# A four-block vision kernel on eight cores: later loads, spread warm-up products, another order of the filter taps, and softplus as one ScalarE function

## The chip, the cores and the metric

The kernel runs as one program on the 8 cores of one Trainium2 chip. Two cores share one of the four images: each computes the whole chain for its image and stores 128 of the 256 output channels (the odd core gets the image turned by 180 degrees and the channels rolled by half). The metric is the device time of the slowest core in microseconds; before the change the median of three runs is 212.44 (211.82 to 213.04).

## The reference, cut to what matters

The input is (4, 256, 32, 32) in float32. Four blocks follow each other, each with a normalisation over groups of 8 channels ahead of it and its result added to the input:

```python
# block 0: attention with keys and values from a 2x2 strided convolution
q    = conv1x1(x, q_w)
x_ds = layernorm_over_channels(conv2x2_stride2(x, ds_w))
k, v = split(conv1x1(x_ds, kv_w))
out  = softmax(q.T @ k * scale) @ v          # 8 heads of 32, 1024 queries, 256 keys
# block 1: four groups of 64 channels, each a selective scan over the 1024 positions
xd, z = split(x @ in_proj_w.T);  z = silu(z)
u     = silu(conv3x3_depthwise(xd) + cb)     # read row by row or column by column
delta = softplus(dt_proj @ (x_proj @ u) + dt_b)
h     = exp(-exp(A_log) * delta) * h_prev + delta * u * B      # 1024 steps
y     = h * C + Ds * u
out   = (layernorm(y) * z) @ out_proj.T      # times a channel gate, sigmoid(fc2(relu(fc1(mean))))
# block 2: attention over channels (a 32 x 32 softmax per head)
# block 3: a sum of max-pools of width 1, 3, ..., 13, weighted per channel by a small network
```

## The kernel before, in words

Channels lie on the 128 partitions in two chunks (`cc` or `m` is 0 or 1), the 1024 positions along the free axis in two halves of 512. Every engine has its instruction list written out by hand, and the lists meet through step semaphores: `STEPS` (lines 36 to 104) names the results of an engine in a stage in order, an instruction that makes one adds 1 to the stage's semaphore, and a reader waits for the place of the name. So the order on each engine is fixed, and an instruction that waits holds all behind it on its engine. PSUM has eight banks, `BANK` says which product goes where, and `take` (line 1221) makes TensorE wait for the last readers of a bank.

Loads. SP issues everything at the start, in order (lines 309 to 318): the image in four parts, the small constants `FIRST`, then WQ, WDS (strided convolution), MAT, WKV, IPXD and the broadcast filter taps `cw`, and last SQUARE, LOW and WIDE (the weights of blocks 1 to 3 and of the attention's projection). Later SP copies the rounded queries into a stacked layout, QST (`queries`), and the rows of maxima (`maxima`); POOL issues the copies of the queries' low parts (`low_queries`, line 659).

Warm-up products. `busy(n, k)` (line 1229) makes n products of constants, 512 columns each in f16, into a bank that nobody reads. They stand where TensorE would be idle: 12 at the start, 8 after the first group sums, others ahead of later stages.

Preparation. Group sums, scales, the normalised image G0 (DVE), the strided convolution (TensorE, line 1326), its normalisation over channels (ACT and DVE, lines 397 to 406 and 791 to 801; line 797 scales by the inverse deviation and reads two SBUF tiles), the queries of chunk 0, and then the keys (line 1278). POOL meanwhile multiplies the taps into the block-1 input weights (WC, line 671), and only then, in its list, issues `low_queries(0)` and takes `low_keys(1)`. DVE rounds WC to WCH in f16 (line 781); POOL makes the rest WCL (line 698).

Attention. Four units of two heads by 512 queries. Scores go through three banks to DVE, which takes row maxima (line 817); the maxima are transposed, sent back as two rows of QST, and the shifted scores are computed again and go to ACT for the exponential (line 425). TensorE interleaves scores of one unit with the shifted scores of an earlier one, and with what is left of queries, keys and values (`run`, `after`, `spaced`, lines 1295 to 1311).

Block 1. ACT's functions sit in table sets; `table(n)` loads one by hand. After the normalisation, ACT loads the silu set, takes gates z of pair 0 (`gate(0)`), the two convolutions of pair 0 (`convolved`, line 502), the gates of pair 1, loads the exp and ln set, and makes softplus of pair 0 in three passes: a relu of 20 - v, an exp, an ln of one plus it; DVE adds the linear part (`delta`, line 940). Then `decay(0)`, the silu set again, the convolutions of pair 1, the exp and ln set, softplus and decay of pair 1. TensorE's order around it is gate(0), convolutions of pair 0, gate(1), fc1, v of pair 0, low convolution of pair 1, B of pair 0, convolution (1,0), fc2, convolution (1,1), C of pair 0, v and B of pair 1, then centring and variances. DVE runs the recurrence (line 958), one pair after the other.

Pooling. DVE makes the widening maxima one after the other; TensorE adds them up through scaled diagonals (line 1686), which ACT makes once the weights are known.

## Time and profile before

| | us |
|---|---|
| median of 3 runs | 212.44 (211.82 to 213.04) |
| the profiled execution's own time | 212.28 |
| its span, slowest core (5) | 210.4 |
| spans of the 8 cores | 206.8 to 210.4 |
| PE busy / DVE busy / ACT busy / POOL busy | 189.5 / 138.1 / 110.6 / 35.3 |
| share of the chain that ended last: PE / DVE / ACT / DMA | 62% / 18% / 12% / 3% |

The span runs from the first to the last instruction of the slowest core; the execution takes 1.9 us more. In the profile a matmul of float32 data shows as two instructions. PEclk is the clock that TensorE was granted, 1.00 being 2.4 GHz and 0.50 being 1.2 GHz; a mean between them tells how a stretch was split. The chain of waits goes back from the last instruction to what released each step. An entry such as `[2.39 <-DVE XDS L801]` is the idle time of the engine ahead of an instruction and what ended it. PE's busy time includes the warm-up products.

### The profile page before, as it was taken

How to read it: one execution, taken by the hardware profiler on the slowest of the kernel's cores; microseconds unless marked ns; L12 is line 12 of the kernel's file. 1: busy time of each engine (PE TensorE's matmuls, PEld its weight loads, DVE VectorE, ACT ScalarE, POOL GpSimd, SP SyncE). 2: the span in 40 equal slices, each digit the busy share in tenths (PEclk: the TensorE clock that was granted, in tenths of full speed). 3: DMA queues.
4: the chain of work that ended last, by engine and by line, in shares of the span. 5: the costliest groups of instructions: out<-in, count | busy, mean ns of one | idle time of the engine just before them, and what ended most of it. 6: DMA issues, size and time to landing. Idle time of an engine off the chain costs nothing.

```text
span 210.4 us, 2709 instructions; the slowest of 8 cores (206.8 to 210.4 us)
## 1 busy us (share of the span) xinstructions
PE 189.5 (90%) x969; PEld 91.7 (44%) x969; DVE 138.1 (66%) x267; ACT 110.6 (53%) x214; POOL 35.3 (17%) x27
## 2 busy tenths in 40 slices
PE   7299959999899999999999989799998986997793
PEld 2169535565323235445434432132435675643341
DVE  2541495899674434679953969946667726579994
ACT  2111514468588934459998995664950702045700
POOL 4000654479900300000000000003700000000000
PEclk9759979999999999999999999999999999999699
DMA  6998963041000000000000000000000000000002
GB/s 140 267 293 167 283 227 98 3 109 44 5 1 0 3 0 0 0 0 0 3 0 3 0 0 0 0 2 0 5 0 0 0 0 3 0 0 3 0 0 100
DMA packets 4042, 9.25 MB, mean 44 GB/s; under 512 B 893, under 2 KB 2173, under 8 KB 3646
## 3 DMA queue, kind: packets, MB, share of 16 engines
q1 hardware_dynamic: 3774, 8.56, 15.1%
q0 software_dynamic: 256, 0.52, 1.0%
q8 instruction: 8, 0.13, 0.2%
q14 instruction: 4, 0.03, 0.0%
HBM read 6.96 MB, written 0.52 MB: 36 GB/s over the span
## 4 chain that ended last, share of the span: by engine, by line
PE 62%; DVE 18%; ACT 12%; DMA 3%; issue 3%; SPq 1%; POOL 1%; DVEq 0%; POOLq 0%
PE PSB L1252 13%; PE PSB L1686 5%; PE PSB L1278 4%; PE PSB L1326 4%; PE PSB L1387 4%; PE PSB L1376 3%; DMA X<-in_x 3%; ACT BIG L502 3%; PE PSB L1610 3%; PE PSB L1361 3%; PE PSB L1403 2%; PE PSB L1234 2%; PE PSB L1488 2%; PE PSB L1562 2%; PE PSB L1545 2%
## 5 line engine op out<-in xcount | busy, mean ns | idle before, releaser
L1234 PE MATMUL PSB<-WARM 128*128 128x512 f16 x84 | 23.1, 427 | 1.5 <-DVE EPS L721 1.5
L817 DVE TENSOR_REDUCE NEGMAX<-PSB 128x2 f32<-128x512 f32 x32 | 20.2, 679 | 2.1 <-PE PSB L1361 1.9
L425 ACT ACTIVATE BIG<-PSB 128x512 f32<-128x512 f32 x32 | 17.3, 598 | 4.0 <-PE PSB L1376 3.8
L712 POOL MEMSET BIG<- 128x5780 f32 x1 | 4.9, 4914 | 72.1 <-PE PSB L1545 72.1
L1234 PEld LDWEIGHTS PSB<-WARM 128*128 128x128 f16 x84 | 8.8, 112 | 12.5 <-issue 5.0
L1361 PE MATMUL PSB<-KST,QST 96*128 96x256 f16 x64 | 11.6, 273 | 1.2 <-DVE NEGMAX L817 0.6
L1686 PE MATMUL PSB<-BIG,WDS 128*128 128x512 f32 x22 | 11.4, 681 | 1.1 <-ACT WDS L641 1.1
L1376 PE MATMUL PSB<-QST,KST 98*128 98x512 f16 x32 | 11.4, 383 | 0.6 <-ACT BIG L425 0.4
L1278 PE MATMUL PSB<-XDS,WK 128*96 128x256 f32 x32 | 9.3, 436 | 2.4 <-DVE XDS L801 2.4
L1361 PEld LDWEIGHTS PSB<-KST,QST 96*128 96x128 f16 x64 | 5.5, 97 | 9.4 <-DVE NEGMAX L817 4.7
L671 POOL TENSOR_TENSOR BIG<-IPXD,BIG 128x1152 f32<-128x1152 f32 x2 | 5.4, 2710 | 20.0 <-DMA BIG<-in_cw 20.0
L1488 PE MATMUL PSB<-QST,WCH 128*64 128x512 f16 x72 | 8.5, 385 | 0.0
L1534 PE MATMUL PSB<-BIG,MAT 64*64 64x512 f32 x16 | 7.5, 823 | 1.2 <-DVE BIG L969 1.2
L1387 PE MATMUL PSB<-BIG,VT 128*32 128x512 f32 x64 | 8.5, 601 | 0.0
L1326 PEld LDWEIGHTS PSB<-G,WDS 128*128 128x128 f32 x64 | 8.3, 208 | 0.4 <-DMA WDS<-in_wds 0.3
L1326 PE MATMUL PSB<-G,WDS 128*128 128x128 f32 x64 | 8.2, 290 | 0.0
L1278 PEld LDWEIGHTS PSB<-XDS,WK 128*96 128x96 f32 x32 | 5.8, 191 | 5.0 <-issue 3.2
L1686 PEld LDWEIGHTS PSB<-BIG,WDS 128*128 128x128 f32 x22 | 4.7, 215 | 7.5 <-issue 7.0
L1497 PE MATMUL PSB<-BIG,SQUARE 128*128 128x512 f32 x16 | 7.8, 612 | 0.0
L389 ACT ACTIVATE KST<-PSB,FIRST 96x256 f16<-96x256 f32 x8 | 3.3, 464 | 8.5 <-PE PSB L1278 8.5
L1267 PE MATMUL PSB<-G,WQ 128*128 128x512 f32 x16 | 7.8, 597 | 0.0
L502 ACT ACTIVATE BIG<-PSB,SQUARE 64x512 f32<-64x512 f32 x8 | 7.3, 910 | 0.4 <-PE PSB L1488 0.3
(256 smaller groups left out, 387.0 us busy)
## 6 DMA issues: line engine op xcount, KB each, us to landing
WIDE<-in_wide SPq DMA_DIRECT2D x1, 1536.0 KB
BIG<-in_cw SPq DMA_DIRECT2D x1, 1152.0 KB, 16.3
X<-in_x SPq DMA_DIRECT2D x4, 256.0 KB, 4.8
WDS<-in_wds SPq DMA_DIRECT2D x1, 1024.0 KB, 9.4
QST<-QH SPq DMA_DIRECT2D x16, 64.0 KB, 2.1
SQUARE<-in_square SPq DMA_DIRECT2D x1, 556.5 KB
WKV<-in_wkv SPq DMA_DIRECT2D x1, 512.0 KB, 11.1
QST<-QL POOLq DMA_DIRECT2D x8, 64.0 KB, 2.1
```

The source lines that it names most:

```text
L425: e.activation(PROB[:, 8 * u + n, :], bank(f"st{u}_{n}")[:, :], ACT.Exp).then_inc(*act_a.step(f"p{u}_{n}"))
L502: e.activation(in_scan_order(gi, U[:, cc, :], half), image(bank(f"xd{cc}_{gi}")[rows_, :]), ACT.Silu, bias=CBH[rows_, cc, gi:gi + 1]).then ...
L817: e.tensor_reduce(NEGMAX[:, u, 2 * n:2 * n + 2], bank(f"s{u}_{n}")[:, :].rearrange("p (t k) -> p t k", t=2), AX.X, ALU.max, negate=True).t ...
L1234: e.matmul(PSB[k][:, :], WARM[:, 0:P], WARM[:, :], start=True, stop=True)
L1252: mm = e.matmul(s[:, :], w(cc), src[:, cc, hs(half)], start=(cc == 0), stop=(cc == CC - 1))
L1278: mm = e.matmul(s[0:96, n * NK:(n + 1) * NK], WK3[:, cc, 2 * i + n].rearrange("p a d -> p (a d)"), XDS[:, cc, :], start=(cc == 0), stop=(c ...
L1326: mm = e.matmul(convolved[m][:, at:at + NK // 2], WDS[:, cc, n % 4, m * P:(m + 1) * P], image(G0[:, cc, :])[:, 16 * half + dy:16 * half + ...
L1361: mm = e.matmul(s[:, t * NK:(t + 1) * NK], QST[0:96, u % 2, h, at:at + P], KST[0:96, h, :], start=True, stop=True)
L1376: e.matmul(s[:, :], KST[0:98, h, kt * P:(kt + 1) * P], QST[0:98, u % 2, h, :], start=True, stop=True)\
L1387: mm = e.matmul(bank(f"pv{g}")[HD * j:HD * j + HD, :], VT[:, kt, 4 * (g // 2) + j, :], PROB[:, 8 * g + 4 * kt + j, :], start=(kt == 0), st ...
L1488: mm = e.matmul(bank(f"xd{cc}_{gi}")[64 * half:64 * half + 64, :], WCH[:, cc, gi, n, :], XS[gi][:, cc, dy + 16 * half:dy + 16 * half + 16, ...
L1686: e.matmul(bank(f"acc_{half}")[:, :], DG[:, k, :], inner(k, half), start=(k == 1), stop=(k == KPOOL - 2 + half))\
```

## The change

Five parts, in the order of the program.

Loads: SQUARE, LOW and the first of WIDE's six matrices are issued by SP only after the copies of the chunk-1 queries, ahead of the second unit's rows of maxima; the other five of WIDE after the last rows of maxima, with a semaphore of their own that TensorE waits for ahead of `fold1`.

Warm-up: 15 products more between the partial statistics at the start; the 8 after the group sums become 3 and, after the inverse deviation, 5; 2 new ones ahead of the keys; 4 new ones into bank 3 ahead of `gate(0)` in block 1 (the constant there was 0); 11 in place of 8 ahead of the last group sums; 4 + 1 in place of 5 and 2 + 2 + 1 in place of 4 in the pooling stage.

Order: `query(1, 0)` runs right behind the keys, ahead of the scores. POOL issues `low_queries(0)` first, then the taps of chunk 0, then `low_keys(1)`, then the taps of chunk 1. ACT, not DVE, rounds WC to WCH, behind its last keys.

Softplus: one activation per half reads v from PSUM with the bias dt_b and writes delta, under table set 24; the relu, exp and ln passes and DVE's `delta` go.

Block 1's order on ACT: softplus(0), decay(0), and only then gate(1) with the convolutions of pair 1; `decay(1)` ahead of `gate_exp`. DVE takes `gate_1p` and its reciprocal behind the second recurrence.

```diff
+            for dst, src in ((SQUARE, square), (LOW, low), (WIDE[:, 0], wide[:, 0])):
+                sp.dma_start(flat(dst), src).then_inc(late_loaded, 16)
             for u in range(1, 4):
                 maxima(u)
+            sp.dma_start(WIDE[:, 1:6], wide[:, 1:6]).then_inc(wide_loaded, 16)
...
             high_keys(2)
             high_keys(3)
+            for cc in range(CC):
+                e.wait_ge(*pool_s.at(f"wc{cc}"))
+                e.activation(WCH[:, cc], WC[:, cc], ACT.Copy).then_inc(*act_s.step(f"wch{cc}"))
...
             def softplus(cc):
                 for half in range(2):
                     e.wait_ge(*pe_b.at(f"v{cc}_{half}"))
-                    e.activation(PS[:, 2 * cc + 1, hs(half)], bank(f"v{cc}_{half}")[:, :], ACT.Relu, bias=B20[:, cc:cc + 1], scale=-1.0)\
...
+                    e.activation(PS[:, 2 * cc, hs(half)], bank(f"v{cc}_{half}")[:, :], ACT.Softplus, bias=col("dt_b", cc))\
+                     .then_inc(*act_b.step(f"delta{cc}_{half}"))
...
             gate(0)
             convolved(0, 0)
             convolved(0, 1)
-            gate(1)
+            table(SOFTPLUS_TABLE)
+            softplus(0)
             table(EXP_LN_TABLE)
-            softplus(0)
             decay(0)
             table(SILU_TABLE)
+            gate(1)
             convolved(1, 0)
             convolved(1, 1)
+            table(SOFTPLUS_TABLE)
+            softplus(1)
             table(EXP_LN_TABLE)
-            softplus(1)
+            decay(1)
             e.wait_ge(*dve_b.at("gate_in"))
             e.activation(GT[:, :], GT[:, :], ACT.Exp, scale=-1.0).then_inc(*act_b.step("gate_exp"))
-            decay(1)
...
             e.wait_ge(*dve_f.at("ql0_1"))
             low_queries(0)
+            e.wait_ge(taps_loaded, 32)
+            taps(0)
...
+            e.wait_ge(*pool_s.at("wc0"))
             low_keys(1)
+            e.wait_ge(*pool_f.at("kl1"))
+            taps(1)
...
-            delta(0)
             inputs(0)
             increments(0)
...
             inputs(1)
-            delta(1)
+            increments(1)
+            scan(1)
             e.wait_ge(*act_b.at("gate_exp"))
             e.tensor_scalar(GT[:, :], GT[:, :], 1.0, None, ALU.add).then_inc(*dve_b.step("gate_1p"))
-            increments(1)
             e.wait_ge(*dve_b.at("gate_1p"))
             e.reciprocal(GS[:, :], GT[:, :]).then_inc(*dve_b.step("gate"))
-            scan(1)
             summed(1)
...
             busy(WARM_START, BANK["warm"])
+            for part, n in (("00", 4), ("01", 8), ("10", 3)):
+                e.wait_ge(*dve_f.at(f"gn_st0_{part}"))
+                busy(n, BANK["warm"])
             e.wait_ge(first_loaded, 16)
             group_sums(0, pe_f, dve_f)
-            busy(WARM_FIRST, BANK["warm"])
+            busy(3, BANK["warm"])
+            e.wait_ge(*act_f.at("gn_rstd0"))
+            busy(5, BANK["warm"])
...
             e.wait_ge(*dve_s.at("wk1"))
+            e.wait_ge(*dve_f.at("w0_0"))
+            busy(2, BANK["warm"])
             e.wait_ge(*dve_f.at("n0_1"))
-            run(after(keys(0), keys(1)))
+            run(after(keys(0), keys(1), query(1, 0)))
...
-            run(after(scores(0), scores(1)), spaced(1, query(1, 0), query(1, 1), keys(2), keys(3)))
+            run(after(scores(0), scores(1)), spaced(1, query(1, 1), keys(2), keys(3)))
...
-            busy(WARM_LN1, 3)
+            e.wait_ge(*dve_c.at("n1_0_0"))
+            busy(4, 3)
             gate(0)
...
-            busy(WARM_SCORE, 3)
+            busy(2, 3)
+            e.wait_ge(*act_l.at("sc"))
+            busy(2, 3)
+            e.wait_ge(*act_l.at("sc"))
+            busy(1, 3)
```

## Rows read from the trace of the kernel before

**Rows 1.** Stretches of core 5: length, busy per engine (instructions), clock, DMA.

```profile
13.40:16.00 2.60, 2.60 (x17) 2.59 (x16) 0.41 (x1) 0.00 (x0) 0.00 (x0) 0.67 1.06 296
16.00:19.00 3.00, 3.00 (x29) 3.00 (x28) 0.70 (x3) 0.00 (x0) 0.00 (x0) 1.00 0.89 178
98.00:102.00 4.00, 4.00 (x43) 1.59 (x44) 3.80 (x5) 3.95 (x6) 0.00 (x0) 1.00 0.01 4
195.80:199.00 3.20, 3.20 (x4) 1.27 (x5) 3.10 (x4) 3.08 (x9) 0.00 (x0) 0.53 0.00 0
```

**Rows 2.** Chain of waits of core 5: start, us, what.

```profile
13.62 7.97 PE PSB L1326 x64
25.22 3.24 DVE XDS L797 x2
195.79 11.42 PE PSB L1686 x22
```

**Rows 3.** DMA issues of the page (KB each, us to landing); one issue on SP's timeline.

```profile
BIG<-in_cw SPq DMA_DIRECT2D x1, 1152.0 KB, 16.3
...
WDS<-in_wds SPq DMA_DIRECT2D x1, 1024.0 KB, 9.4
QST<-QH SPq DMA_DIRECT2D x16, 64.0 KB, 2.1
...
3.54 0.43 SPq L315 DMA_DIRECT2D WDS<-in_wds  x1
```

**Rows 4.** Timeline of core 5, POOL: start, us, what, idle before.

```profile
22.68 5.50 POOL L671 TENSOR_TENSOR BIG<-IPXD,BIG 128x1152 f32<-128x1152 f32 x2 [19.96 <-DMA BIG<-in_cw]
30.61 2.72 POOL L662 DMA_DIRECT2D QST<-QL  x4 [2.44 <-DVE QL L775]
36.17 1.15 POOL L679 TENSOR_TENSOR KST<-PSUM,KST 32x512 f16<-32x512 f32 x1 [2.84 <-ACT PSUM L392]
48.58 4.81 POOL L698 TENSOR_TENSOR WCL<-BIG,WCH 64x1152 f16<-64x1152 f32 x2
```

**Rows 5.** Timeline of core 6, DVE and PE ahead of the scores.

```profile
25.02 0.88 DVE L797 SCALAR_TENSOR_TENSOR XDS<-XDS,FIRST,VAR 128x256 f32<-128x256 f32 x2 [0.36 <-ACT VAR L406]
...
26.57 3.67 PE L1278 MATMUL PSB<-XDS,WK 128*96 128x256 f32 x16
31.38 0.38 PE L1361 MATMUL PSB<-KST,QST 96*128 96x256 f16 x2 [1.15 <-DMA QST<-QL]
```

**Rows 6.** Timeline of core 5, PE: preparation, start of shifted scores, block 1.

```profile
29.14 5.17 PE L1278 MATMUL PSB<-XDS,WK 128*96 128x256 f32 x16 [2.39 <-DVE XDS L801]
46.03 0.38 PE L1376 MATMUL PSB<-QST,KST 98*128 98x512 f16 x1
54.10 0.38 PE L1376 MATMUL PSB<-QST,KST 98*128 98x512 f16 x1
117.11 2.18 PE L1488 MATMUL PSB<-QST,WCH 128*64 128x512 f16 x18
121.80 1.98 PE L1497 MATMUL PSB<-BIG,WD 128*128 128x512 f32 x4 [0.60 <-ACT BIG L502]
134.17 3.63 PE L1534 MATMUL PSB<-BIG,MAT 64*64 64x512 f32 x8 [1.15 <-DVE BIG L969]
```

**Rows 7.** Timeline of core 5, DVE: maxima and the last instruction.

```profile
42.19 4.85 DVE L817 TENSOR_REDUCE NEGMAX<-PSB 128x2 f32<-128x512 f32 x8
48.16 5.16 DVE L817 TENSOR_REDUCE NEGMAX<-PSB 128x2 f32<-128x512 f32 x8
207.24 0.69 DVE L1216 TENSOR_TENSOR OA<-OA,PSB 128x512 f32<-128x512 f32 x1 [0.60 <-PE PSB L1686]
```

**Rows 8.** Timeline of core 5, ACT: block 1.

```profile
106.17 2.29 ACT L502 ACTIVATE BIG<-PSB,SQUARE 64x512 f32<-64x512 f32 x2 [0.28 <-PE PSB L1488]
109.59 1.28 ACT L352 ACT_TABLE_LOAD   x1
110.89 1.27 ACT L510 ACTIVATE BIG<-PSB,B 128x512 f32<-128x512 f32 x2
```

More of the change, by code:

```diff
@@ L77 @@
     "dve_setup":
-        "warm eps5 eps1 eps wk0 wk1 b20 wch0 wch1 pb0 pb1 wd wp10 wp11 w2s w2m w2v0 w2v1 wpc0 wpc1 w2q w2k",
+        "warm eps5 eps wk0 wk1 pb0 pb1 wd wp10 wp11 w2s w2m w2v0 w2v1 wpc0 wpc1 w2q w2k",
     "dve_prep":
@@ L89 @@
     "dve_scan":
[3 rows of a table removed]
+        "gap gap1 hm1 ub0_0 ub0_1 dbu0 gate_in scan0 hc0_0 hc0_1 y0 ub1_0 ub1_1 dbu1 scan1 hc1_0 hc1_1 gate_1p gate y1 gs "
+        "yn0_0 yz0_0 yn0_1 yz0_1 xm0_0 yn1_0 yz1_0 yn1_1 yz1_1 xm0_1 xm1_0 xm1_1 var2_0 var2_1 r2_0_0 r2_1_0 x2_0_0 "
+        "r2_0_1 x2_1_0 r2_1_1 x2_0_1 x2_1_1",
     "dve_chan":
@@ L277, in program @@
         x_loaded = [sem(f"x_loaded_{n}") for n in range(2 * CC)]
-        first_loaded, mats_loaded, query_loaded, down_loaded, kv_loaded, late_loaded, taps_loaded = (
-            sem(f"{n}_loaded") for n in ("first", "mats", "query", "down", "kv", "late", "taps"))
+        first_loaded, mats_loaded, query_loaded, down_loaded, kv_loaded, late_loaded, taps_loaded, wide_loaded = (
+            sem(f"{n}_loaded") for n in ("first", "mats", "query", "down", "kv", "late", "taps", "wide"))
         stacked = [sem(f"queries_stacked_{h}") for h in range(HEADS)]
@@ L663, in low_queries, with taps @@
                      .then_inc(low_stacked[4 * m + j], 16)
-            e.wait_ge(taps_loaded, 32)
-            for cc in range(CC):
+            def taps(cc):
                 e.wait_ge(*pool_s.at(f"wc{cc - 1}" if cc else "ones"))
@@ L804, in _ @@
                 low_queries(half)
-            for cc in range(CC):
-                high_taps(cc)
             def low_keys(h):
@@ L934, in _ @@
                 e.tensor_tensor(w[:, :, :], w[:, :, :], off, ALU.subtract).then_inc(*dve_s.step(label))
-            def delta(cc):
-                for half in range(2):
-                    e.wait_ge(*act_b.at(f"lv{cc}_{half}"))
-                    e.scalar_tensor_tensor(out=PS[:, 2 * cc, hs(half)], in0=bank(f"v{cc}_{half}")[:, :], scalar=col("dt_b", cc),
-                                           in1=PS[:, 2 * cc + 1, hs(half)], op0=ALU.add, op1=ALU.max).then_inc(*dve_b.step(f"delta{cc}_{half}"))
             def inputs(cc):
```

58 lines of the change are left out of this document (22 added, 36 removed), and 3 rows, old and new, of the table STEPS.

## The prediction

> **What bounds the kernel now.** I read the page's head first: the slowest of eight cores took 210.4 us, the quickest 206.8 (the table above has both), so what makes one core slower than another is part of the time. The chain of waits runs through TensorE for 62% and through DVE and ACT for the rest; I went through the timelines of the stages that the change touches, on core 5 (slowest) and core 6 (quickest).
>
> Preparation, to the first shifted scores at 46.03 [rows 6]. TensorE's granted clock is 0.67 on average from 13.4 to 16 us and 1.00 after [rows 1]: the strided convolution begins at 1.2 GHz, and its 64 instructions take 7.97 us [rows 2], where 29 of them take 3.00 at 2.4 GHz [rows 1]. DVE's scaling (line 797) takes 3.24 us for two instructions on core 5 [rows 2] and 0.88 on core 6 [rows 5]. On core 5 POOL multiplies the taps from 22.68 to 28.2 [rows 4], over it; on core 6 the taps had arrived sooner. TensorE waits 2.39 us for that and then makes the keys in 5.17 [rows 6], against 3.67 on core 6 [rows 5].
>
> Attention after that repeats the same pattern on both cores. Block 1 is a relay of ACT, TensorE and DVE. TensorE has no idle time from 98 to 102 [rows 1]. In the pooling stage the clock is 0.53 over 195.8 to 199 [rows 1], the 22 instructions take 11.42 us [rows 2], and the last DVE sum sits 0.60 us idle for them [rows 7].
>
> **Part 1: preparation.** WDS lands 9.4 us after its issue at 3.54, at 12.9 [rows 3]. The 15 extra products follow the image parts as they come, and the 5 behind the inverse deviation lie in time in which TensorE waited; they free the convolution to start at 13.0 in place of 13.62, and, if they hold the clock, at 3.00 / 29 = 0.103 us each [rows 1], 6.6 to 6.8 us for 64. It ends at 19.8 in place of 21.6: 1.7 us. The bounds are 0 (the clock falls all the same) and 1.8.
>
> POOL now issues `low_queries(0)` ahead of the taps, so line 797 runs free: 3.24 - 0.88 = 2.36 us on core 5, nothing on core 6. The normalised keys' input is ready at 29.0 - 1.7 - 2.4 = 24.9; TensorE ends its queries at 26.7 - 1.7 = 25.0 and the 2 warm-up products (512 columns at 2.4 GHz, 0.21 each) at 25.5, so here they cost 0.4 and keep the clock. Keys of 3.6 us [rows 5] end at 29.1; `query(1, 0)`, moved ahead, adds 1.7, and scores begin at 30.8 in place of 34.2. On core 6 they waited 1.15 us for the copies of low queries [rows 5]; issued from 26.6 on at 2.72 / 4 each and landing 2.1 later [rows 3, 4] the first is there at 29.4.
>
> Scores are then DVE's: 16 maxima at 4.85 / 8 to 5.16 / 8 = 0.61 to 0.65 us [rows 7], with two small copies about 10.9 us from 31.1, to 42.0; before they ended at 42.19 + 4.85 = 47.0. TensorE has one query less to fit in between. Shifted scores begin at about 41.9 in place of 46.03, **4.1 us sooner**.
>
> What could hold it: POOL. Copies from 26.6 to 29.3, taps of chunk 0 in 5.50 / 2 = 2.75 to 32.0, `low_keys(1)` in 1.15 [rows 4] to 33.2, just when scores of that head come up (33.3). Taps of chunk 1 to 35.9, then two low queries, copies and `low_keys(2)`, about 41, with the third unit due at 41.6. The slack is half a microsecond; a loss of 0.5 is possible, and I leave it in the range. ACT rounds the taps behind its last keys: by its 1.27 / 2 for 512 columns [rows 8], 1152 columns cost at most 1.43, two 2.9, and end near 42.5, half a microsecond behind the first shifted scores; before, ACT was late by about as much with its key copies.
>
> Loads: SP is through with the chunk-1 queries at about 43 and issues 0.56 + 0.26 + 0.26 = 1.07 MB ahead of the second unit's maxima. At 296 GB/s [rows 1] these take 3.6 us, to 47.5, and the rows of maxima land at about 48.5. The second unit's shifted scores began at 54.10 [rows 6], now at 50.0: hidden, with 1.5 us left. The 1.3 MB behind the last maxima have some 20 us. From here to block 1 TensorE is full and the 4.1 carry over. What was saved by ending DVE's rounding of the taps lay in idle time: nothing.
>
> **Part 2: block 1.** Four products stand ahead of `gate(0)` where TensorE has no idle time [rows 1] and their wait is long over: 4 x 0.21 = 0.85 us lost. The last long convolution activation of pair 0 ends at 108.46 [rows 8], now (on the old scale) at 109.3. ACT then runs load 1.28, softplus 1.27 (the price of its relu passes [rows 8], 512 columns from PSUM with a bias; bounds below), load 1.28, decay 1.15, load 1.28, gates 1.1, and is free at 116.8, where it was at 118.0. But it doesn't get work: convolution (1,1) ended on TensorE at 119.2 [rows 6], now at 120.05, and its activations take 2.29 [rows 8], to 122.35. TensorE began v of pair 1 at 121.80 [rows 6]; now 122.4. The whole saving of the first pair is lost, and 0.6 more.
>
> Second pair: softplus ends at 125.1, load and decay at 127.6. DVE is later than that: B of pair 1 comes 4.35 us behind v's start, 126.2 at its last half multiplied 126.9, increments 128.1, recurrence 2.3, products with C 1.3, the two gate instructions now ahead of the sum 0.25, sum 1.3: 133.2. TensorE's own queue, from v on, took 134.17 - 1.15 - 121.80 = 11.2 us [rows 6], so it is free at 133.6. Centring of pair 1 starts there and not at 134.17: **0.55 us sooner**. Softplus has no row. Below, it could cost half its relu price; that gains nothing, since DVE and TensorE end last. Above, it may cost as much as the old way from the first relu at 110.89 to the last step ahead of the decay, 5.0 us a pair by estimate, 3.7 more. ACT would be free at 120.5 and start the long activations of pair 1 1.9 us later, and the second pair's decay would end 3.2 behind DVE's increments: 4.6 us in all. I take 1.27, the nearest row in form.
>
> ACT_TABLE_LOAD is 1.28 us and the next activation starts 0.02 behind it [rows 8]; two more such loads are in the sum. The Trainium skill (ScalarE: Activation LUTs, What ACT_TABLE_LOAD costs) prices every switch to another set at about 2.66 us, a drain of 1.38 included. These rows don't show the drain; by the page, three switches of 1.38 more in the first pair and two in the second would turn block 1 from a gain of 0.5 to a loss of about 3.6.
>
> **Part 3: the end.** The products ahead of the last scores grow from 9 to 10 and stand closer together. The clock may hold; then 22 instructions take 22 x 1024 / 2400 = 9.4 us and DVE's last sum follows at once: 0.60 [rows 7]. It can't give more, as DVE's own maxima end last. Bounds 0 and 0.65; I take 0.5. The three more ahead of the group sums fill idle time of 0.4 and cost at most 0.2.
>
> **Sum.** 4.1 + 0.55 + 0.5 = 5.1 us of the profiled execution's 212.28, 1.9 of which lie outside the span: 207.2. The median of the runs is 0.16 above it; 207.3.
>
> **Rivals.**
> A, the clock falls at the start and at the end in spite of the spread products: there are still gaps of 0.4 to 0.8 us up to 13.0. Then 1.7 and 0.5 don't come: 207.3 + 2.2 = 209.5. For it: TensorE fell on all cores there with 8 products; against: the idle time from 6.0 to 9.6 is filled.
> B, POOL holds DVE back in the maxima. The taps now run between 29.3 and 35.9, beside them. If two instructions of 2.75 block DVE as line 797 was blocked, 5.5 us of a DVE-bound stretch go: 212.8. Against: 8 maxima took 5.16 beside POOL's 4.81 us of line 698 and 4.85 beside less [rows 4, 7]. The Trainium skill (SBUF — State Buffer, SBUF: two separate sides) says that only a DVE instruction with two SBUF inputs or in a two-port mode meets the lock; the maxima read PSUM, and the rows agree.
> C, the slower side: the second unit's maxima queue behind the late loads. In the loading phase transfers behind others took 9.4 us (WDS) and 16.3 us (the taps) to land [rows 3]. Issued at 45.1, the rows would be there at 54.5 or 61.4: a stall of 4.5 or 11.4 us at 50.0, and 211.8 or 218.7. It decides for slower from a landing 11.1 us behind the issue. Against: copies of queries issued at 27.6, with loads running, landed in 2.1 [rows 3].
> D, a switch to or from softplus's set costs more than its load, say as much again, 1.28. The first pair is free at 119.4, still ahead of convolution (1,1). In the second, the decay ends at 130.2, 2.1 behind DVE, 1.7 of it beyond TensorE's queue: 209.0. The rows of four loads in front of other sets speak against it. (By the page cited above a drain of that kind exists.)
> E, the attention stretch gives too: the query's 1.7 us that TensorE no longer fits in count beside the 4.1, as DVE's maxima are quicker than TensorE there: 205.6.
>
> **Numbers.** Forecast 0.62, A 0.17, B 0.03, C 0.06, D 0.05, E 0.07. No change is within 0.5% (1.06 us), which is about what a measurement of this kernel can tell. Faster: forecast, A, D and E, 0.91; same: B and the short end of C, 0.05; slower: the long end of C, 0.04. The range takes in A, D and E and leaves out B, C and the upper end of softplus (211.9): 205.4 to 210.4. The step I am least sure of is the carry of the 4.1 through attention, where TensorE and DVE share the load.
>
> **What would show it.** Clock 1.00 over 13 to 16 and line 797 at 0.88 on every core; keys in 3.6 us; shifted scores near 42; no wait for the maxima's rows at 50; the softplus activation at 0.64; TensorE idle before v of pair 1 as ACT waits for convolution (1,1); the last sum without idle time. Wrong would be a first shifted score later than 44, a stall in front of the second unit, or a gap behind a table load.

## The result, and the profile after

The changed kernel takes 215.25 us (median of 20 runs), the kernel before 213.03 beside it; the ratio is 1.010 (95% interval 1.0078 to 1.0123). It is about 1% slower, where 207.3 us were predicted. The profiled execution took 213.56 us, 211.5 of which are its span on core 7; the eight spans run from 208.4 to 211.5 (before: 206.8 to 210.4). In the diffs and fences below, line numbers are those of each kernel's own text. On some of the chips used below, groups of cores ran stretches at a granted clock of 0.81, whatever the kernel, which adds 2 to 20 us to the slowest core; where one die stayed free of them, the spans of its cores are compared (median of the four, then median over the executions), and it is called the undisturbed die.

The head of the profile page, first of the kernel before (core 5), then of the kernel after (core 7): the granted clock in 40 slices of 5.3 us.

```profile
PEclk9759979999999999999999999999999999999699
```

```profile
PEclk9999999997699999999999999999999999999999
```

The clock's digits have lost the dips at the start and near the end and have a new one in slices 10 and 11, about 48 to 58 us. TensorE's timeline of the same core shows what lies ahead of it (columns: start, us, what, idle time before it and what ended that):

```profile
13.35 7.46 PE L1313 MATMUL PSB<-G,WDS 128*128 128x128 f32 x64 [0.55 <-DMA WDS<-in_wds]
...
26.24 3.62 PE L1265 MATMUL PSB<-XDS,WK 128*96 128x256 f32 x16
...
42.41 0.38 PE L1365 MATMUL PSB<-QST,KST 98*128 98x512 f16 x1
...
48.48 0.39 PE L1350 MATMUL PSB<-KST,QST 96*128 96x256 f16 x2
52.90 0.61 PE L1365 MATMUL PSB<-QST,KST 98*128 98x512 f16 x1 [4.03 <-DMA QST<-ML]
53.44 1.94 PE L1376 MATMUL PSB<-BIG,VT 128*32 128x512 f32 x8
...
57.95 1.06 PE L1376 MATMUL PSB<-BIG,VT 128*32 128x512 f32 x8
...
77.41 1.98 PE L1234 MATMUL PSB<-OA,WIDE 128*128 128x512 f32 x4
```

The preparation is quicker: the convolution takes 7.46 us for 7.97 [rows 2] (6.6 to 6.8 were expected), the keys 3.62 for 5.17, and the first shifted scores begin at 42.41 in place of 46.03 [rows 6]. That is 3.6 us sooner than on the slowest core of before, but that core was an exception: over the eight cores they began at 41.94 to 46.03 before (mean 43.8) and begin at 41.26 to 42.69 now (mean 42.1), 1.7 us sooner. Then TensorE waits 4.03 us in front of the second unit's first shifted scores, for ML, one of the two rows of maxima. Behind the wait the eight weighted products take 1.94 us, and 1.06 four microseconds later. The windows give the clock beside it (length, busy time and instructions of PE, PEld, DVE, ACT and POOL, clock, DMA share, GB/s):

```profile
46.00:50.00 4.00, 2.47 (x14) 0.92 (x12) 3.70 (x7) 3.28 (x7) 3.65 (x3) 1.00 0.87 209
50.00:52.00 2.00, 0.00 (x0) 0.00 (x0) 0.00 (x0) 0.00 (x0) 2.00 (x1) 0.53 0.50 131
52.00:54.00 2.00, 1.10 (x5) 0.30 (x9) 0.00 (x0) 0.46 (x1) 1.86 (x1) 0.50 0.00 1
54.00:57.00 3.00, 3.00 (x15) 0.87 (x7) 0.80 (x3) 0.55 (x2) 0.00 (x0) 0.51 0.00 0
57.00:60.00 3.00, 2.83 (x18) 0.87 (x17) 2.17 (x5) 1.78 (x4) 0.00 (x0) 1.00 0.02 3
```

PE, DVE and ACT all do nothing from 50 to 52 us, so the wait is on the path, and from 50 to 57 us the clock is at its lower level of 1.2 GHz. What the rows of maxima waited for is on SP's timeline (start, us, what):

```profile
44.15 0.58 SPq L337 DMA_DIRECT2D SQUARE<-in_square  x1
44.77 0.51 SPq L337 DMA_DIRECT2D LOW<-in_low  x1
45.32 0.37 SPq L337 DMA_DIRECT2D WIDE<-in_wide  x1
45.74 0.58 SPq L329 DMA_DIRECT2D QST<-MH  x1
46.36 0.66 SPq L329 DMA_DIRECT2D QST<-ML  x1
```

Their landing is in the DMA issues of 43 to 50 us on the same core (count, KB each, us from issue to landing):

```profile
QST<-MH SPq DMA_DIRECT2D x1, 4.0 KB, 5.9
QST<-ML SPq DMA_DIRECT2D x1, 4.0 KB, 6.5
```

Two rows of 4 KB, issued right behind 1.07 MB on the same queue, land 5.9 and 6.5 us later. All eight cores have the wait (1.61 to 4.03 us), and on all eight ML lands 4.6 to 6.5 us behind its issue; on the kernel before, the medians of these rows were 1.7. From the first shifted scores to the first output product (42.41 to 77.41) core 7 takes 35.0 us; all eight cores of before took 29.51 or 29.52 (core 5: 46.03 to 75.54), the same as a core without a wait whose clock is 1.00 there in any variant below. The stall with what follows it thus costs core 7 5.49 us: 4.03 idle, and 1.46 more at the lower clock. Over the eight cores the stretch is 3.84 to 5.49 us longer than 29.51.

On cores 1 and 4 not all of that is the stall's: there the clock falls at the first shifted scores already, 8 us ahead of the wait. The windows of core 4, whose first shifted score starts at 42.04, and below them core 5 of before ahead of its own (46.03):

```profile
40.00:42.00 2.00, 1.15 (x8) 0.43 (x7) 2.00 (x4) 1.98 (x4) 1.94 (x4) 1.00 0.55 127
42.00:44.00 2.00, 2.00 (x8) 1.42 (x7) 1.32 (x3) 1.55 (x2) 1.91 (x3) 0.58 0.71 167
```

```profile
44.00:46.00 2.00, 1.89 (x13) 1.30 (x12) 2.00 (x5) 0.92 (x4) 1.48 (x2) 1.00 0.59 131
```

Ahead of that place TensorE is busy for 1.15 of 2 us with the new order and was for 1.89 with the old one, in which keys stood between the last scores; now queries and keys are through sooner, and TensorE waits for DVE's maxima. What it costs is told with the run with the old end.

Block 1 on core 7, TensorE's timeline:

```profile
99.92 1.03 PE L1216 MATMUL PSB<-WARM 128*128 128x512 f16 x4
...
124.42 1.98 PE L1487 MATMUL PSB<-BIG,WD 128*128 128x512 f32 x4 [0.49 <-ACT BIG L504]
...
135.57 2.77 PE L1525 MATMUL PSB<-BIG,MAT 64*64 64x512 f32 x7
```

And ACT's:

```profile
111.22 1.28 ACT L351 ACT_TABLE_LOAD   x1
112.52 1.47 ACT L511 ACTIVATE BIG<-PSB,FIRST 128x512 f32<-128x512 f32 x2
114.00 1.28 ACT L351 ACT_TABLE_LOAD   x1
...
122.06 2.31 ACT L504 ACTIVATE BIG<-PSB,SQUARE 64x512 f32<-64x512 f32 x2 [1.24 <-PE PSB L1478]
```

Two softplus activations take 1.47 us, where 1.27 was assumed, and each table load 1.28, with the next activation at once. ACT is 1.24 us idle for convolution (1,1), so the first pair's saving goes, as predicted. The four products ahead of `gate(0)` show as they were priced: v of pair 0 comes 33.9 us behind the first output product on all eight cores and came 33.0 behind it before. The centring starts with no idle time ahead of it (1.15 before, [rows 6]): its distance from the first output product is 58.16 us for 58.63.

The end, TensorE's last group and DVE's:

```profile
197.21 9.98 PE L1683 MATMUL PSB<-BIG,WDS 128*128 128x512 f32 x22 [0.85 <-ACT WDS L638]
```

```profile
207.37 1.28 DVE L1198 TENSOR_TENSOR OA<-OA,PSB 128x512 f32<-128x512 f32 x2
```

The 22 products take 9.98 us for 11.42 [rows 2], and DVE's last sum has no idle time ahead of it any more [rows 7].

### The profile page after: what moved, and what is told of

The parts are those of the page before. It is cut to its first block, busy times and chain, and to the rows that moved or that the text cites. A ratio compares the mean times of both kernels' runs of the same rounds, so it can differ in the third digit from the quotient of the medians.

```text
span 211.5 us, 2751 instructions; the slowest of 8 cores (208.4 to 211.5 us)
## 1 busy us (share of the span) xinstructions
PE 192.1 (91%) x994; PEld 91.3 (43%) x994; DVE 131.8 (62%) x259; ACT 110.8 (52%) x212; POOL 34.8 (16%) x27
## 4 chain that ended last, share of the span: by engine, by line
PE 65%; DVE 18%; DMA 8%; ACT 3%; issue 2%; SPq 1%; DVEq 0%
PE PSB L1234 13%; DMA WDS<-in_wds 5%; PE PSB L1487 4%; PE PSB L1376 4%; PE PSB L1478 4%; DVE NEGMAX L807 4%; PE PSB L1313 4%; PE PSB L1525 3%; DMA QST<-ML 3%; DVE BIG L1151 3%; PE PSB L1265 3%; PE PSB L1254 3%; PE PSB L1601 3%; PE PSB L1365 3%; DVE BIG L1158 2%; PE PSB L1392 2%
## 5 line engine op out<-in xcount | busy, mean ns | idle before, releaser
L1216 PE MATMUL PSB<-WARM 128*128 128x512 f16 x109 | 27.9, 402 | 2.4 <-DVE EPS L721 1.5
L1216 PEld LDWEIGHTS PSB<-WARM 128*128 128x128 f16 x109 | 10.8, 105 | 16.8 <-issue 4.5
L1683 PE MATMUL PSB<-BIG,WDS 128*128 128x512 f32 x22 | 10.0, 599 | 0.9 <-ACT WDS L638 0.9
L1376 PE MATMUL PSB<-BIG,VT 128*32 128x512 f32 x64 | 9.3, 659 | 0.0
L659 POOL DMA_DIRECT2D QST<-QL x8 | 4.5, 560 | 25.4 <-DVE QL L775 25.1
L1365 PEld LDWEIGHTS PSB<-QST,KST 98*128 98x128 f16 x32 | 2.9, 103 | 12.3 <-DMA QST<-ML 4.3
L1313 PE MATMUL PSB<-G,WDS 128*128 128x128 f32 x64 | 7.5, 275 | 0.6 <-DMA WDS<-in_wds 0.6
L1265 PE MATMUL PSB<-XDS,WK 128*96 128x256 f32 x32 | 7.7, 379 | 0.0
L1313 PEld LDWEIGHTS PSB<-G,WDS 128*128 128x128 f32 x64 | 7.3, 188 | 1.0 <-DMA WDS<-in_wds 1.0
L1234 PE MATMUL PSB<-BIG,WIDE 128*128 128x512 f32 x16 | 7.3, 599 | 0.0
```

Of the source, the lines that this page charges most:

```text
L1216: e.matmul(PSB[k][:, :], WARM[:, 0:P], WARM[:, :], start=True, stop=True)
L1234: mm = e.matmul(s[:, :], w(cc), src[:, cc, hs(half)], start=(cc == 0), stop=(cc == CC - 1))
L1265: mm = e.matmul(s[0:96, n * NK:(n + 1) * NK], WK3[:, cc, 2 * i + n].rearrange("p a d -> p (a d)"), XDS[:, cc, :], start=(cc == 0), stop=(c ...
L1313: mm = e.matmul(convolved[m][:, at:at + NK // 2], WDS[:, cc, n % 4, m * P:(m + 1) * P], image(G0[:, cc, :])[:, 16 * half + dy:16 * half + ...
L1365: e.matmul(s[:, :], KST[0:98, h, kt * P:(kt + 1) * P], QST[0:98, u % 2, h, :], start=True, stop=True)\
L1376: mm = e.matmul(bank(f"pv{g}")[HD * j:HD * j + HD, :], VT[:, kt, 4 * (g // 2) + j, :], PROB[:, 8 * g + 4 * kt + j, :], start=(kt == 0), st ...
```

## The experiments

**The late loads early.**

```diff
             sp.dma_start(BIG[:, 8192:...], cw.partition_broadcast(P)).then_inc(taps_loaded, 16)
+            for dst, src in ((SQUARE, square), (LOW, low), (WIDE[:, 0], wide[:, 0])):
+                sp.dma_start(flat(dst), src).then_inc(late_loaded, 16)
...
             queries(1, (1, 2, 3))
-            for dst, src in ((SQUARE, square), (LOW, low), (WIDE[:, 0], wide[:, 0])):
-                sp.dma_start(flat(dst), src).then_inc(late_loaded, 16)
```

> The changed kernel with SQUARE, LOW and WIDE[:, 0] issued right behind the taps (as before); WIDE[:, 1:6] stays behind the last maxima. Theory (the late loads hold back the second unit's rows of maxima: a stall of 1.6 to 4.0 us and a stretch at 1.2 GHz behind it): the rows land about 2 us behind their issue, no core waits more than 0.5 us in front of the second unit's shifted scores, no clock dip over 50 to 57, and the kernel takes 4.5 to 6 us less than the changed one: 207 to 209 us, 0.973 to 0.983 of the kernel before. Rival (something else is slow: softplus and its table loads, the warm-up products, the rounding on ACT): the stall goes or stays, but the time falls by under 2 us, to a ratio of 1.0 to 1.01. A third: the early loads delay the taps or the first loads again, as in the kernel before, so that line 790 or the convolution gets slower and 1 to 2 us of the gain are lost.

The stall is gone on all cores. But the time was 213.4 us: from 167 us on, most cores of this chip had a clock of 0.81. The kernel before took 233.35 beside it, as its cores were at 0.81 nearly throughout on this chip, so the ratio (0.914) says nothing of the change. The windows of the slowest core, core 2 (PE's busy time, clock, DMA share, GB/s):

```profile
40.00:80.00 40.00, 37.75 (x220) 1.00 0.17 51
...
168.00:192.00 24.00, 22.42 (x170) 0.81 0.00 1
```

A core of another execution that stayed at 0.999 had a span of 205.0. So the kernel was put on two other chips, first beside the changed one:

> The variant with SQUARE, LOW and WIDE[:, 0] issued right behind the taps, once more, as the base for the other three on this chip. Theory: no stall ahead of the second unit; 207 to 209 us where the clock stays at 1.00, about 213 where it stands at 0.81 from 167 us on. Rival: the time is that of the changed kernel within 1 us on either clock.

> The changed kernel itself once more, beside the next three on one chip. In the first set of runs the variant with early loads had lost its stall, but TensorE's granted clock stood at 0.81 on most cores from 167 us to the end, a level that the changed kernel did not show in its own profile. Theory (the level belongs to the chip and to how steadily TensorE works, not to the place of the loads): beside the variants on one chip, the changed kernel shows 0.81 too, in the last stages, and is 4 to 6 us slower than the variant with early loads. Rival (the stall of 2 to 4 us keeps the clock from falling to 0.81 later, so that it costs nothing in the end): the changed kernel stays at 1.00 over 167 to 208 while the variant falls, and the two times are within 1 us.

On the undisturbed die the spans were 205.9 us for the variant, 210.8 for the changed kernel and 208.2 for the kernel before (an execution of 1058 us of the changed kernel and one of 229.8 of the kernel before are left out): the three loads' place is worth 4.9 us, and the theory holds. On the other die, at 0.81 to 0.95 over 16 to 48 us, they were 210.4, 215.3 and 210.2. On the undisturbed die both have a clock of 1.00 from 64 to 200 us (core 0), so the rival (the stall pays itself back in clock) falls.

> The variant with early loads, once more, as the base of the next three. Theory: cores of an undisturbed die at 205.4 to 206.5 us of span, and where both dies are undisturbed 207.5 to 208.5 us in all, 0.975 to 0.98 of the kernel before; on a chip on which one die falls to 0.81 in stretches, the same as the kernel before within 1 us. Rival (one die in two falls to 0.81 because of the variant): it does so on every chip.

Here neither die had long stretches at 0.81: 210.26 us, the kernel before 212.21, ratio 0.990 (0.987 to 0.993). The stall's place on core 7 of this variant, TensorE:

```profile
48.37 0.38 PE L1350 MATMUL PSB<-KST,QST 96*128 96x256 f16 x2
48.72 0.38 PE L1365 MATMUL PSB<-QST,KST 98*128 98x512 f16 x1
49.03 1.07 PE L1376 MATMUL PSB<-BIG,VT 128*32 128x512 f32 x8
```

Its row of maxima, on SP's timeline and in the DMA issues of 43 to 50 us:

```profile
45.14 0.89 SPq L331 DMA_DIRECT2D QST<-ML  x1
```

```profile
QST<-ML SPq DMA_DIRECT2D x1, 4.0 KB, 2.2
```

ML lands 2.2 us behind its issue, at 47.3, and is wanted at 48.72: the slack without any load ahead of it is 1.4 us. The time is 2 us less than before, and not the 4 to 5 expected; the execution with the trace took 209.02, with spans of 205.8 to 206.9, and in each of the other five some core was at 207.8 us or more.

**The loads one place back.** The same three lines behind `maxima(1)`, ahead of `maxima(2)`.

> The changed kernel with the three late loads moved one place back on SP's queue: behind maxima(1), ahead of maxima(2). Theory: the second unit's rows land in 2 us and its stall goes; the third unit's rows are issued some 5 us later, when most of the 1.07 MB has moved, so at most a short wait (under 1 us) is seen there; 4 to 6 us less than the changed kernel. Rival (it is not the queue's order): no gain, or the same stall of 2 to 4 us one unit later.

213.69 us on the chip of the first variant (213.4), with the same 0.81 late. No core waits for a row of maxima, of the second unit or of a later one, and ML lands 1.7 to 2.6 us behind its issue (medians): core 0 has 29.51 us from its first shifted scores (42.17) to its first output product (71.68). So it isn't that the loads run in this stage, but that the second unit's rows stand behind them.

**Only the loads late.** The kernel before, with the loads at their new place, the rest of WIDE behind the last maxima, and the wait for it.

> The kernel before with nothing changed but the place of the late loads (SQUARE, LOW, WIDE[:, 0] behind the queries of chunk 1, WIDE[:, 1:6] behind the last maxima). Theory: the same wait for the rows of the second unit, 2 to 4 us, with the clock at 1.2 GHz behind it: 3 to 5.5 us slower than the kernel before, ratio 1.014 to 1.026. Its DVE maxima end later (47 us), so the loads may start later too, but the rows behind them wait as long. Rival (the loads only hurt because the rest of the change had moved the second unit forward): under 1 us slower. What could offset: taps landing sooner, as nothing but the first loads is then with them, so DVE's line 797 falls from 3.2 to 0.9 us on the slow cores, a gain of up to 2.4.

The first time nearly all executions of both kernels had cores at 0.81 nearly throughout, and no time is read from it. The second time:

> The kernel before with only the place of the late loads changed, once more, as the first time no undisturbed run of the kernel before stood beside it. Theory: TensorE waits 1.5 to 4 us for the rows of maxima of the second unit and falls to 1.2 GHz behind that; compared on the cores of an undisturbed die it is 3 to 5.5 us slower than the kernel before. Rival: under 1 us slower, as the taps land sooner without the loads behind them and DVE's line 797 falls from 3.2 to 0.9 us.

Ratio 1.021 (1.016 to 1.026): this edit alone makes the kernel before 4.6 us slower (218.03 for 213.44, medians of all executions), and on the undisturbed die 4.7 (212.6 for 207.9). TensorE of core 5:

```profile
48.89 0.38 PE L1362 MATMUL PSB<-KST,QST 96*128 96x256 f16 x2
52.17 0.61 PE L1377 MATMUL PSB<-QST,KST 98*128 98x512 f16 x1 [2.90 <-DMA QST<-ML]
52.71 1.94 PE L1388 MATMUL PSB<-BIG,VT 128*32 128x512 f32 x8
```

It is the same picture: the wait, and 1.94 us for eight products behind it. From the first shifted scores (42.82) to the first output product (78.45) this core takes 35.63 us. The rest of the change isn't needed for the stall.

The offset that was expected came too, so that 4.6 is what is left over. Without the other loads behind them the taps land 12.8 and 13.4 us behind their issue (cores 5 and 4; 15.4 on core 4 of the kernel before on this chip), POOL is through with them sooner, and DVE's scaling by the inverse deviation (line 798 here) takes 0.88 us on seven cores and 1.35 on one, with POOL's order as it was. On the kernel before, line 797 took 2.88 to 3.78 us on five of eight cores of this chip.

**A quarter of the bytes late.** SQUARE and LOW early, WIDE[:, 0] left in place.

> The changed kernel with SQUARE and LOW issued early and only WIDE[:, 0], 0.26 MB, left ahead of the second unit's rows of maxima. Theory (the rows wait for the bytes ahead of them): with a quarter of the 1.07 MB the rows land 1.5 to 2.5 us later than undisturbed ones, 3 to 4.5 us behind their issue, and TensorE waits under 1 us; 4 to 5 us less than the changed kernel. Rival (it is any large transfer on the queue, or the issue itself, not its bytes): the rows still take 5 us and more, and the stall of 2 to 4 us stays.

Undisturbed die 206.0 us, the kernel before 207.9. Only cores 4 and 7 wait for ML, 0.25 and 0.63 us. It lands 2.1 us (core 5) to 4.0 us (core 7) behind its issue, where core 7 of the variant above had 2.2 with nothing ahead. So 0.26 MB costs up to 1.8 us, and the 1.07 MB 2.4 to 4.3 by its 4.6 to 6.5 on the cores of the kernel after: the delay grows with the bytes, and this one nearly fits under the slack.

**The four products ahead of gate(0).**

```diff
-            e.wait_ge(*dve_c.at("n1_0_0"))
-            busy(4, 3)
             gate(0)
```

> The changed kernel with early loads, and without the wait and the four warm-up products ahead of gate(0). Theory: TensorE has no idle time there, so the four products of 0.21 us lie on the path: 0.85 us less than the variant with early loads. Rival: they cover a gap; without them the clock falls in block 1 and the time is the same or up to 1 us longer.

> Early loads and no warm-up products ahead of gate(0): the version that should beat both. Theory: on an undisturbed die 205.1 us of span (206.0 of the variant with early loads, less 0.85), some 3 us under the kernel before and 6 under the changed one; over all cores 0.975 to 0.985 of the kernel before where no die is disturbed. Rival (without them the clock falls in block 1): the same as with them, or more.

> The variant with early loads and without the four warm-up products ahead of gate(0). Theory: 0.85 us less than with them on undisturbed cores, with block 1 otherwise the same. Rival: within 0.3 us of it.

212.66 us on the first chip (variant with them: 213.4). On the second an undisturbed die of 205.2 us, the kernel before 207.9. On the third 209.64 us (with them 210.26), ratio 0.988 (0.985 to 0.992). The differences of 0.6 and 0.7 us in the time lie within the spread of the executions (209.02 to 210.58 with the products, 209.41 to 210.91 without); the traces settle it: v of pair 0 comes 33.05 us behind the first output product on all cores at full clock, 33.9 with the products, and the clock stays at 1.00 through block 1. They cost 0.85 us and save nothing. This version has the lowest time of those tried, and beats both kernels.

**Block 1 as before.** Early loads; softplus by Relu, Exp and Ln, `delta` on DVE, ACT's and DVE's order as before, the four products kept.

> The variant with early loads, with block 1 as before but for the four warm-up products: softplus by Relu, Exp, Ln and DVE's delta, ACT's gates of the second pair ahead of the table load, DVE's gate instructions ahead of the recurrence. Theory (Part 2 of the prediction: the first pair's saving is lost to convolution (1,1), the second pair gives 1.4): 1.0 to 1.8 us slower than the variant with early loads, with centring of pair 1 that much later behind the end of block 0. Rival (softplus with two more table loads costs more than it saves): 0 to 2 us faster.

Undisturbed die 207.1 us, for 205.9: the new softplus and orders together are worth 1.2; no run parts the two. Its TensorE (core 0), beside that of the variant with early loads (core 0):

```profile
130.83 1.92 PE L1542 MATMUL PSB<-BIG,MAT 64*64 64x512 f32 x5 [1.15 <-DVE BIG L968]
```

```profile
129.61 2.77 PE L1525 MATMUL PSB<-BIG,MAT 64*64 64x512 f32 x7
```

From the first output product (71.30 and 71.45) that is 59.53 and 58.16 us, a difference of 1.37.

**The start as before.** Early loads; 12 products and 8 behind the group sums, none ahead of the keys.

> The variant with early loads, with the warm-up products of the start as before (12, then 8 behind the group sums; none ahead of the keys). Theory 1 (they hold the clock at 2.4 GHz in the convolution, worth 1.7 us, and no more): 1.0 to 2.2 us slower than the variant with early loads. Theory 2: in the first set of runs every execution of the kernel before fell to 0.81 from 24 us on, and none of the variants with the new start did before 167 us; if the step of all cores from 1.2 to 2.4 GHz in the convolution sets it off, this kernel takes 228 to 234 us on such a chip. Rival: the start has nothing to do with it, and this kernel shows 0.81 only from 167 us on, like the variant.

Undisturbed die 207.0 us, for 205.9. The windows of core 0 (PE busy, clock, DMA share, GB/s) with the old start, and then with the new one:

```profile
8.00:16.00 8.00, 5.74 (x20) 0.62 1.00 305
```

```profile
8.00:16.00 8.00, 6.81 (x44) 1.00 1.04 327
```

The keys begin at 27.84 and 25.84 on these cores, and at 25.95 to 27.26 and 25.66 to 26.55 on the other three of the die: with the old start the convolution takes 7.90 to 8.61 us on three cores and 7.47 on one, with the new one 7.46 or 7.47 on all. Theory 1 holds. Theory 2 falls, as far as this chip can tell: both kernels have the 0.81 on one die at 16 to 48 us.

**The first of POOL's two multiplications as before.** The second stays behind `low_keys(1)`, so this is half of the old order.

> The variant with early loads, with POOL's first tap multiplication ahead of the low queries' copies, as before. Theory: where the taps arrive before DVE's line 790 is through, DVE is blocked and the keys begin 1 to 2.4 us later; on the slowest core that is 1 to 2 us of the end time, on the others under 0.5. Rival (the copies of low queries are late anyway, or the taps multiplied early help the later stages): under 0.3 us on every core.

209.9 us, for 210.26, ratio 0.988 (0.985 to 0.992): no slower. The blocking is seen: on core 1, where the taps arrive at 22.18, DVE's line 790 takes 1.9 us, and on core 0, where they arrive at 19.33, 0.9 (DVE's groups of 18 to 32 us of both: busy us, mean ns of one, idle time before):

```profile
L790 DVE SCALAR_TENSOR_TENSOR XDS<-XDS,FIRST,VAR 128x256 f32<-128x256 f32 x2 | 1.9, 980 | 0.4 <-ACT VAR L405 0.4
```

```profile
L790 DVE SCALAR_TENSOR_TENSOR XDS<-XDS,FIRST,VAR 128x256 f32<-128x256 f32 x2 | 0.9, 483 | 0.4 <-ACT VAR L405 0.4
```

It is 1.0 us at most, on three of eight cores, with one multiplication of 2.6 us there in place of the two of 5.5 [rows 4]. And at this length it is hardly on the path: TensorE's keys begin on core 1 at 26.06 with no idle time ahead of them, behind the two products at 25.54; on core 4 they wait 0.24. These three have spans of 205.5 to 206.1; the slowest, core 7 with 207.8, had line 790 at 0.9 and a clock of 0.83 from 20 to 36 us. So the run doesn't test the whole of the old order, in which the block lasts up to three times as long. The traces of before and after do show that whole:

```profile
24.45 3.46 DVE L797 SCALAR_TENSOR_TENSOR XDS<-XDS,FIRST,VAR 128x256 f32<-128x256 f32 x2 [0.36 <-ACT VAR L406]
```

```profile
28.58 3.67 PE L1278 MATMUL PSB<-XDS,WK 128*96 128x256 f32 x16 [2.61 <-DVE XDS L801]
```

This is core 2 of before. Four of its eight cores had it, cores 1, 2, 5 and 7, with line 797 at 1.96 to 3.46 us and TensorE waiting 1.11 to 2.61 for it; on the kernel after it is 0.88 on all eight. The change brought the taps sooner (loads) and moved POOL's work back (order) at once; either alone takes most of the block away, as the run with only the loads late shows on one side and the variant with early loads and POOL's new order on the other (0.88 on all cores).

These two windows of 20 to 36 us, cores 5 and 6, one die of the same execution (PE's busy time, clock, DMA share, GB/s), show how the level of 0.81 comes:

```profile
20.00:36.00 16.00, 16.00 (x71) 1.00 0.31 79
```

```profile
20.00:36.00 16.00, 16.00 (x52) 0.82 0.30 76
```

Cores 6 and 7 are at 0.82 and 0.83 there, cores 4 and 5 at 1.00.

**The end as before.**

> The variant with early loads, with the warm-up products of the end as before (8, 5 and 4). Theory: the clock falls to about 0.5 in the first 3 us of the last 22 scores, which take 11.3 to 11.4 us for 9.98, but DVE's maxima end last by a little: 0.4 to 0.7 us slower on undisturbed cores. Rival: the clock falls nowhere and the time is the same within 0.2 us.

210.32 us, for 210.26: no difference in the time. On core 4, with the old products, the clock does not fall:

```profile
191.73 9.98 PE L1677 MATMUL PSB<-BIG,WDS 128*128 128x512 f32 x22 [1.06 <-ACT WDS L638]
```

On core 1 of the same execution it does (0.67 over 192 to 196). On five of the eight cores the 22 products take 11.11 to 12.76 us, and on three 9.98 or 9.99. In the variant with early loads it is one core of eight (11.34; the others 9.97 or 9.98), on the kernel after one too (core 1, 11.32), and on the kernel before all eight (10.40 to 12.66). So the clock falls as the theory had it on five cores, and the new products prevent that on nearly every core; the 0.4 to 0.7 us that it was to be worth don't show in the time of the slowest.

The two slowest cores of this execution, 1 and 2 (208.2 and 208.0), have another loss, which the old end has nothing to do with: the clock falls at the first shifted scores, as on cores 1 and 4 of the kernel after, and the stretch to the first output product takes 31.18 and 31.19 us, 1.67 more than 29.51.

**The kernel before, for its own trace.**

> The kernel before, for its own trace on the chip of the next three. Theory (a die can fall to 0.81 in stretches whatever the kernel): where a die is disturbed, its cores show 0.81 to 0.95 over 16 to 48 us here too, and spans 2 to 20 us longer than the other die's. Rival (only kernels with the new start do): this one stays at 1.00 on all cores but for the dips in the convolution (10 to 16 us) and the pooling stage (195 to 200 us).

The theory holds. Cores 0 to 3 have a clock of 0.81 in stretches between 20 and 28 us, as core 3 shows, and spans of 208.0 to 212.0; cores 4 to 7 have 207.7 to 209.2.

```profile
20.00:28.00 8.00, 8.00 (x28) 0.81 0.58 203
```

## Why the prediction was wrong

The step that failed is the paragraph **Loads** of Part 1. It gave the 1.07 MB 3.6 us and had the second unit's rows land at 48.5, wanted at 50.0, "hidden, with 1.5 us left". Four of its numbers were off. The loads are issued from 44.15 on and not from 43. They don't move at the 296 GB/s of the loading phase [rows 1]: the windows have 209 GB/s over 46 to 50 us and 131 over 50 to 52, 1.1 MB in some 6 us. Only 1.0 us was allowed for the rows behind the last byte, where such rows took 1.7 us from issue to landing on the kernel before. Together, from the first load's issue to the landing of ML (46.36 + 6.49 = 52.85) it is 8.7 us. And the second unit's shifted scores were wanted at 48.87 (52.90 less 4.03), not 50.0, as the wrong row had been taken for them. Each unit has eight; on core 5 of before the ninth, 6.42 us behind the first, is this one, and not the one at 54.10 of [rows 6]:

```profile
52.45 0.38 PE L1376 MATMUL PSB<-QST,KST 98*128 98x512 f16 x1
```

With that row, and 4.1 us sooner, the rows would have been wanted at 48.35: by the prediction's own landing time the slack was nothing, not 1.5 us. It came to -4.0.

This was rival C, at a chance of 0.06, with a stall of 4.5 and a total of 211.8 us. Its mechanism, rows that queue behind the late loads, is right. That its size is so near the 4.03 of core 7 is luck: it had the rows land 9.4 us behind their issue (6.5 measured) and wanted them 1.1 us too late. Its price lacked the clock, which is at 1.2 GHz behind the wait and costs core 7 1.5 us more, and it called the change slower only from a landing 11.1 us behind the issue, as it set the stall against a gain of 5.1 that most cores don't have. The argument against it (copies of queries landed in 2.1 us with loads running) was weak: those loads had been issued some 20 us ahead of the copies, and these 1 to 2 us ahead of the rows.

Without the stall the prediction would still have been 3 us too low (210.26 and 212.21 on one chip, -2.0, where -5.1 was forecast). The sum was made for core 5 alone, and Part 1's 4.1 us are what that core had to gain. There they came, and more: its first shifted scores went from 46.03 to 41.26. Over all eight cores the mean gain is 1.7, and the slowest core of the kernel after is another. Added up for the mean core, by estimate, 1.7 and 0.5 for block 1 and 0.6 for the end (0.7 on seven of eight cores) make 2.8; the undisturbed die gave 2.3. Point by point:

- Start: 1.7 us expected, 1.1 on the undisturbed die by the run with the old start. On core 5 the convolution ends at 19.73, where 19.8 was forecast, but by two errors that cancel: it starts at 12.27 and not 13.0, and takes 7.46 us and not 6.6 to 6.8. The 0.103 us an instruction that [rows 1] seemed to give was too little; at full clock it is 7.46 / 64 = 0.117 on every core.
- POOL's order and line 797: 2.4 us were entered, with "nothing on core 6". The block was on four of the eight cores of before, so it was part of what made the slowest one slow. It is gone on all cores of the kernel after, by two causes of which the prediction names one: POOL's order, and the taps that land sooner as no other loads run beside them. What the whole of the block is worth in the time stays open, as the run with the old order put one of the two multiplications back.
- Carry through attention: right for a core at full clock, which needs 29.51 us from the first shifted scores to the first output product, before and after. But "TensorE has one query less to fit in between" was put at nothing, and it seems to have a price. With the old order TensorE was busy for 1.88 or 1.89 of the 2 us ahead of the first shifted scores on 24 cores of three traces, and the clock was 1.00 behind them on all. With the new one it was busy for 1.00 to 1.39 on the cores at full clock, and the clock fell to its lower level there on 9 of the 112 cores of fourteen traces. Where no wait came on top of it, that cost 1.67 us, and in two executions the two slowest cores were such ones. The prediction has it neither as a cost nor as a rival. That the emptier stretch is what lets the clock fall is not shown by a run of its own; the traces show only that the two go together.
- Part 2: -0.55 expected, -0.47 measured on core 7 (58.16 for 58.63); by experiment 1.2 to 1.37 from the softplus and orders (1.4 expected, 0.55 + 0.85), and 0.85 lost to the four products, as expected. Softplus at 0.73 us was within its bounds, and rival D (a dearer table switch) did not come: the next activation starts at once behind each load of 1.28 us. The Trainium skill (ScalarE: Activation LUTs, What ACT_TABLE_LOAD costs) would add a drain of 1.38 to each; by its price block 1 would have lost 3.6 us, and the trace doesn't agree.
- Part 3: 0.5 expected. The profile after shows 0.70 on core 7 (the last sum ends 11.44 us behind the start of the 22 products; 12.14 before), and seven of eight cores have their 22 products at 9.97 or 9.98 us, for 10.40 to 12.66 before. The run with the old end shows nothing in the time.
- Rivals: A did not come at the start (1.00 over 13 to 19 us on all cores) and came at the end on one core of eight; B did not (eight maxima still take 4.85 and 5.16 us); E did not.

What stays open: whether the stretches at 0.81 come more often with a TensorE that never rests. On the last chip cores 0 to 3 of the variant with early loads had 0.81 to 0.84 at 20 to 24 us, which the kernel before did not show in its first profile, but on other chips the kernel before and the variant had them alike.

## What to carry to other kernels

A small transfer that someone waits for must not stand on a queue behind a large one that nobody waits for yet: here two rows of 4 KB behind 1.07 MB cost 4 us of idle TensorE, and with the loads one place back on the same queue no core waits for a row any more. When a load is moved, work out landing from issue times and from a rate seen with the same neighbours, find by name the instruction that wants the data, and add what the clock takes behind a wait of several microseconds. A gain that is worked out for the slowest core of one profile isn't the gain in time: read the same place on all cores, and add it up for the cores that will be slowest next. And when work is moved away from a place where TensorE was nearly full, look at the granted clock behind that place on every core: here it fell on some, which no profile of the old order shows.

## What the runs showed of the hardware

- Around a wait of 1.6 to 4.0 us in attention the granted clock fell to 1.2 GHz on all eight cores of the kernel after (50 to 57 us on core 7): 1.46 us on core 7 on top of 4.03 idle.
- Ahead of any such wait it fell too, at the first shifted scores, on 9 of 112 cores with the new order, behind short waits for DVE's maxima, and on none of 24 with the old one; it cost 1.67 us on the seven of them that had no wait later.
- Two rows of 4 KB landed 4.6 to 6.5 us behind their issue with 1.07 MB just ahead of them on the same queue, 2.1 and 4.0 on two cores with 0.26 MB, and with nothing ahead 1.7 on the kernel before and 2.2 on core 7 of the variant with early loads.
- A granted clock of 0.81, between the two levels of 1.2 and 2.4 GHz, came in stretches on each of the four chips that the experiments ran on, and on one of them over nearly all of the kernel before (233 us for 213). The Trainium skill (TensorE: Matmul & The Clock Gate, Seeing it yourself) names a third state of 13/16 of the clock, 1.95 GHz, that a current limit sets for a whole die; 0.81 is that ratio. That it takes the whole die the traces don't bear out: it came by pairs of cores, on cores 6 and 7 of one die over 20 to 36 us with cores 4 and 5 at 1.00 (the run with POOL's first multiplication as before), and in one execution of the kernel before on the first chip cores 2, 3, 6 and 7 had spans of 226 to 231 us and cores 0, 1, 4 and 5 of 205 to 211. The level decides what a variant can win on such a chip: the one with early loads was 2.3 us ahead of the kernel before on the undisturbed die (205.9 for 208.2) and 0.5 us behind it in all (213.65 for 213.1).
- ScalarE's Softplus from PSUM took 0.73 us for 512 columns, hardly more than a Relu (0.64), and its table load 1.28 us like every other.
